# Expert weights dealt to partitions in consecutive rows, read by TensorE with a stride

**Trace summary.** One profiled execution on the slowest core, in us unless ns is written; L12 is line 12 of the kernel. 1 busy time (PEld: TensorE's weight loads), 2 busy tenths in 40 slices (PEclk: granted clock), 3 DMA queues, 4 the chain that ended last, 5 costly groups with the idle time before them and its releaser, 6 DMA issues.

```text
span 2609.3 us, 37247 instructions
## 1 busy us (share of the span) xinstructions
PE 2047.1 (78%) x13540; PEld 1574.2 (60%) x13540; DVE 1485.0 (57%) x3001; ACT 704.4 (27%) x1389; POOL 763.3 (29%) x719
## 2 busy tenths in 40 slices
PE   3968988899427897887887588499789999793991
PEld 2734645566316775666666476466668888683771
DVE  4586567755798659569479775611286123661101
ACT  2532223201433334244244343200132001320110
POOL 3650002001543435445333253500105130601002
PEclk9989899999668998999998788599699999895996
DMA  6210000111600000100000002267602010005553
GB/s 180 77 49 13 13 13 25 39 69 37 214 6 13 22 10 13 31 7 19 19 13 1 32 28 79 87 234 274 174 1 85 13 49 1 1 9 184 183 194 135
DMA packets 98788, 172.73 MB, mean 66 GB/s; under 512 B 20177, under 2 KB 62577, under 8 KB 98635
## 3 DMA queue, kind: packets, MB, share of 16 engines
q1 hardware_dynamic: 83675, 131.88, 15.3%
q0 software_dynamic: 12800, 32.85, 4.3%
q10 hardware_dynamic: 2160, 5.90, 0.6%
HBM read 134.61 MB, written 37.38 MB: 66 GB/s over the span
## 4 chain that ended last, share of the span: by engine, by line
PE 55%; DVE 27%; ACT 5%; issue 5%; DMA 2%; SPq 2%; POOL 2%; DVEq 1%; POOLq 0%; ACTq 0%
PE bank L610 12%; PE bank L611 12%; PE bank L612 12%; PE bank L606 12%; DVE WK L1764 5%; PE bank L695 3%; DVE WK L1578 3%; DVE WK L1795 3%; DVE WK L1771 2%; DVE R2t L1729 2%; ACT WK L1172 2%; PE bank L639 1%; DVE R1t L1791 1%; DVE WK L1793 1%; DVE WK L1830 1%
## 5 line engine op out<-in xcount | busy, mean ns | idle before, releaser
L610 PE MATMUL bank<-WK 125*128 125x250 f16 x800 | 230.1, 288 | 77.6 <-DVE R1t L1781 31.6
L1434 POOL TENSOR_TENSOR WK<-WK 125x250 f32<-125x250 f32 x225 | 175.1, 778 | 356.6 <-DVE WK L1771 342.9
L611 PE MATMUL bank<-WK 125*128 125x250 f16 x800 | 228.5, 286 | 0.0
L612 PE MATMUL bank<-WK 125*128 125x250 f16 x800 | 227.7, 285 | 0.0
L1764 DVE SCALAR_TENSOR_TENSOR WK<-MISC,WK 125x250 f32<-125x250 f32 x250 | 171.9, 752 | 51.8 <-ACT WK L1172 51.8
L1659 DVE TENSOR_SCALAR CTt<-CTt 125x125 f16 x416 | 125.4, 301 | 56.7 <-issue 36.2
L1437 POOL TENSOR_TENSOR WK<-WK 125x1250 f16<-125x1250 f32 x50 | 135.0, 2700 | 70.8 <-ACT WK L1155 70.8
L1660 DVE TENSOR_SCALAR R1t<-CTt,MISC 125x500 f16 x416 | 151.6, 365 | 0.0
L610 PE MATMUL bank<-CTt,RTt 128*125 128x384 f16 x360 | 120.2, 334 | 31.1 <-DVE RTt L1576 29.5
L610 PEld LDWEIGHTS bank<-WK 125*128 125x128 f16 x800 | 82.0, 102 | 98.0 <-issue 45.3
L1042 ACT ACTIVATE WK<-bank 125x512 f16<-125x512 f32 (+2 forms) x172 | 86.6, 572 | 177.3 <-PE bank L612 162.6
(11 more groups left out here) (363 smaller groups left out, 5689.0 us busy)
## 6 DMA issues: line engine op xcount, KB each, us to landing
CTt<-in_L_ffn_W_dram POOLq DMA_DIRECT2D x16, 1152.0 KB, 9.9
WK<-in_L_ffn_wi_dram SPq DMA_DIRECT2D x11, 1152.0 KB, 5.8
WK<-in_L_ffn_wo_dram SPq DMA_DIRECT2D x11, 1152.0 KB, 8.7
WK<-scr_in SPq DMA_DIRECT2D x24, 384.0 KB, 3.2
R1t<-in_L_gnn_W_dram SPq DMA_DIRECT2D x64, 128.0 KB, 2.2
WK<-in_L_mix_W_qkv_dram SPq DMA_DIRECT2D x18, 384.0 KB, 3.5
scr_in<-CTt SPq DMA_DIRECT2D x1, 6912.0 KB, 29.6
WK<-in_L_mix_w_qkv_dram SPq DMA_DIRECT2D x18, 384.0 KB, 3.2
```

The source lines that it names most:

```text
L610: nc.tensor.matmul(o, lhsT[0], rhs[0], start=first, stop=False)
L611: nc.tensor.matmul(o, lhsT[0], rhs[1], start=False, stop=False)
L612: return nc.tensor.matmul(o, lhsT[1], rhs[0], start=False, stop=last)
L1434: do(g.tensor_tensor(S, U[0:TP, 0, :] if t == 1 else S, U[0:TP, t, :], ALU.add), sem("P_sums") if t == t0 + HT - 1 else None)
```

**Old kernel.**

- median of 3 runs: 2614.15 us (2609.99 to 2617.36)
- the profiled execution: its time, its span: 2611.02 us, 2609.3 us
- busy: PE, PEld, DVE, ACT, POOL: 2047.1, 1574.2, 1485.0, 704.4, 763.3 us
- mean granted TensorE clock: 0.887
- DMA: 98788 packets, 172.73 MB; under 2 KB 62577, under 8 KB 98635
- DMA queues, share of 16 engines: q1 (SyncE) 15.3%, q0 (GpSimd) 4.3%

**Computes.**

```python
# layer 0: B = 1, S = 1250, D, F, E = 768, 384, 16, CAP = 64 (rows over the capacity pass through)
expert_in = jnp.einsum('bsec,bsd->becd', dispatch, normed)
h = jax.nn.relu(jnp.einsum('becd,edf->becf', expert_in, wi))
expert_out = jnp.einsum('becf,efd->becd', h, wo)
...
# layer 1: D, F, E = 768, 384, 8, every token to its best expert, no capacity
h = jax.nn.silu(jnp.einsum('td,edf->etf', x, W1) + b1[:, None, :])
y = jnp.einsum('etf,efd->etd', h, W2) + b2[:, None, :]
out = jnp.einsum('te,etd->td', combine, y)
```

**Modification.**

`wi`, `wo`, `W1` and `W2` are dealt to partitions in consecutive rows: partition p gets rows 6p to 6p + 5 of `wi` and `W1`, and rows 3p to 3p + 2 of `wo` and `W2`, one contiguous piece of 9216 bytes each. The contraction over the 768 features then runs over the sets k, k + 6, k + 12, ..., so the transposes of the input tile take columns with a stride of 6 elements (24 bytes). The contraction over the 384 hidden features runs over the sets f, f + 3, ..., so the stationary operand of the first matmul takes columns of `wi` and `W1` with a stride of 3 elements (12 bytes), and the bias `b1` is dealt alike. The numbers of transfers, matmuls and columns stay as they were, and so do all places and waits.

```diff
--- before.py
+++ after.py
@@ -269,6 +269,9 @@
         def kchunks(a):
             return a.rearrange("(k p) n -> p k n", p=128)
 
+        def kspread(a, k):
+            return a.rearrange("(p k) n -> p k n", k=k)
+
         def row(a):
             return a.rearrange("(a n) -> a n", a=1)
 
@@ -540,8 +543,8 @@
                 sp.dma_start(scr_out[e * CAP:(e + 1) * CAP, :], oE[e % 2][0:CAP, :]).then_inc(sem(f"out_kept{e % 2}"), 16)
 
             def weights_of(e):
-                load(wiE[e % 3], kchunks(wi[e]), f"in_we{e % 3}")
-                load(woE[e % 3], kchunks(wo[e]), f"in_we{e % 3}")
+                load(wiE[e % 3], kspread(wi[e], KD), f"in_we{e % 3}")
+                load(woE[e % 3], kspread(wo[e], F0C), f"in_we{e % 3}")
 
             weights_of(0)
             weights_of(1)
@@ -574,7 +577,7 @@
             load_pieces("wg")
             for e in range(E1):
                 with nc.allow_non_contiguous_dma(reason="columns of a short vector"):
-                    sp.dma_start(b1E[:, e, :], F1b[e].rearrange("(f p) -> p f", p=128)).then_inc(sem("in_b1E"), 16)
+                    sp.dma_start(b1E[:, e, :], F1b[e].rearrange("(p f) -> p f", f=F0C)).then_inc(sem("in_b1E"), 16)
                 load(b2row[:, e, :], F2b[e:e + 1, :].to_broadcast([128, D]), "in_b2E")
 
             sp.wait_ge(sem("scattered1"), 16 * T)
@@ -915,7 +918,7 @@
                     ps = group("einT", e, i)
                     for j in range(3):
                         k = 3 * i + j
-                        ins = nc.tensor.transpose(ps[:, j * 128:(j + 1) * 128], ein[:, k * 128:(k + 1) * 128], ident[:, :])
+                        ins = nc.tensor.transpose(ps[:, j * 128:(j + 1) * 128], ein[:, k:D:KD], ident[:, :])
                     close(ins)
                 all_emptied(pe, "einT", e, 1)
                 for d in range(2):
@@ -924,7 +927,7 @@
                     ps = group("eh", e + d)
                     for f in range(F0C):
                         for k in range(KD):
-                            ins = mm(ps[:, f * CAP:(f + 1) * CAP], wiE[b][:, k, f * 128:(f + 1) * 128], einT[:, k, d * CAP:(d + 1) * CAP], k == 0, k == KD - 1)
+                            ins = mm(ps[:, f * CAP:(f + 1) * CAP], wiE[b][:, k, f:F0:F0C], einT[:, k, d * CAP:(d + 1) * CAP], k == 0, k == KD - 1)
                     close(ins)
                     emptied(pe, "eh", e + d)
                     for i in range(2):
@@ -1002,7 +1005,7 @@
                 for i in range(2):
                     for j in range(3):
                         k = 3 * i + j
-                        ins = nc.tensor.transpose(PS[i][:, j * BLK:(j + 1) * BLK], xb[:, k * 128:(k + 1) * 128], ident)
+                        ins = nc.tensor.transpose(PS[i][:, j * BLK:(j + 1) * BLK], xb[:, k:D:KD], ident)
                 ins.then_inc(sem("block_turned"), 1)
 
             pe.wait_ge(sem("in_xb"), 16)
@@ -1016,7 +1019,7 @@
                     pe.wait_ge(sem("block_T_ready"), b + 1)
                     for f in range(F0C):
                         for k in range(KD):
-                            ins = mm(PS[2][:, f * BLK:(f + 1) * BLK], w1E[e % 2][:, k, f * 128:(f + 1) * 128], xbT[:, k, :], k == 0, k == KD - 1)
+                            ins = mm(PS[2][:, f * BLK:(f + 1) * BLK], w1E[e % 2][:, k, f:F1:F0C], xbT[:, k, :], k == 0, k == KD - 1)
                     ins.then_inc(sem("block_h"), 1)
 
                     pe.wait_ge(sem("in_xb"), b * 16 + 32)
@@ -1494,8 +1497,8 @@
             do.settle()
             split_pieces("wg")
             for e in range(2):
-                pool.dma_start(w1E[e], kchunks(F1w[e])).then_inc(sem(f"in_fe{e}"), 16)
-                pool.dma_start(w2E[e], kchunks(F2w[e])).then_inc(sem(f"in_fe{e}"), 16)
+                pool.dma_start(w1E[e], kspread(F1w[e], KD)).then_inc(sem(f"in_fe{e}"), 16)
+                pool.dma_start(w2E[e], kspread(F2w[e], F0C)).then_inc(sem(f"in_fe{e}"), 16)
             pool.wait_ge(sem("slots1"), 1)
             for t in range(T):
                 g.indirect_dma_start(scr_in1, bass.IndirectOffsetOnAxis(ap=slot1[0:TP, t:t + 1], axis=0), R2[0:TP, t, :], None,
@@ -1507,8 +1510,8 @@
 
                 do(g.tensor_tensor(tick, tick, tick, ALU.add))
                 do.settle()
-                pool.dma_start(w1E[e % 2], kchunks(F1w[e])).then_inc(sem(f"in_fe{e % 2}"), 16)
-                pool.dma_start(w2E[e % 2], kchunks(F2w[e])).then_inc(sem(f"in_fe{e % 2}"), 16)
+                pool.dma_start(w1E[e % 2], kspread(F1w[e], KD)).then_inc(sem(f"in_fe{e % 2}"), 16)
+                pool.dma_start(w2E[e % 2], kspread(F2w[e], F0C)).then_inc(sem(f"in_fe{e % 2}"), 16)
             blocks = pool.value_load(first_i[0:1, E1:E1 + 1], min_val=E1, max_val=MAXB)
             pool.wait_ge(sem("block_stored"), blocks * 16 + 16)
             do(g.tensor_tensor(tick, tick, tick, ALU.add))
```

**Outcome.** The edit cost 3.5% of the run time.

| | before | after |
|---|---|---|
| median | 2612.61 us (2609.99 to 2617.36) | 2702.84 us (2701.30 to 2705.37) |
| ratio to before | | 1.0347, 95% interval 1.033 to 1.0365 |
| span of the profiled execution | 2609.3 us | 2700.4 us |
| experts of layer 0: from the first transpose to the last matmul | 1691.9 to 1856.9, 165 us | 1690.9 to 1925.1, 234 us |
| experts of layer 1, likewise | 2409.6 to 2556.1, 147 us | 2473.0 to 2646.5, 174 us |

(The medians of this table are those of the comparison, with one more run of before than above.) The kernel became slower by 3.5%. The span grew by 91 us: 69 us in the experts of layer 0 and 27 us in those of layer 1; the rest of the program gave back about 5 us, half of it in the matmuls for the degrees behind layer 0's experts and half in the last scatter's landing, neither of which the change touches.

The account below looks back on a forecast made before the run. The prediction took TensorE, not the transfers, to bound both expert stages. It took 1 us off the one wait for weights and added nothing for strided loads: 2614 - 1 = 2613 us, range 2605 to 2638 us.

Parts of the forecast that it names:

- TensorE bounds both expert stages, the transfers do not: Expert stages: matmuls bound, 4.22 plus 4.08 us per expert in the first, 8.17 us per block in the second.
- The longer pieces take 1 us off the single wait of 3.3 us: Second expert stage: pair of weight transfers, 10.77 us, shortens by perhaps a tenth, taking 1 us off TensorE's 3.3 us wait.
- A load every 112 ns is a slow enough pace to survive a gap of 12 bytes: First matmuls of both expert stages: strided float32 loads of wi and W1, 128 columns each, keep their pace; nothing added.
- The transposes' gap of 24 bytes is the more doubtful one, up to 17 us: Transposes in both stages: if six doubled from 0.82 us, 8 pairs and 15 blocks pay 0.75 us each, 17 us total.
- The strongest way to be slower: strided loads at half pace, 145 us more, 2759 us: wi and W1 loads at half pace add 128 us, with transposes 145, so 2759; slower by over 0.3% had chance 0.38.

**Why the prediction was wrong.**

The prediction forecast no change, 2613 us with a range of 2605 to 2638; the kernel took 2702.84 us, 1.0347 times the time before.

**The cause.** The layout that gives long pieces on the way in is paid for on the way to TensorE. For wo and W2 in consecutive rows, the first matmul's weights must be read at every third float32, and these loads pace TensorE: in layer 1 one went from 112 ns to 173 ns at full clock (a granted clock of 1.00, 2.4 GHz), (10.36 - 8.17) us more for each block behind the first. In layer 0 the loads slowed down alike, 36 matmul instructions at full clock from 4.22 to 6.52 us. There, with only 64 moving columns between them, they also took TensorE's granted clock from 0.92 to 0.72 over the stage, and so slowed down matmuls that have no stride: the 12 instructions against wo went from 4.08 to 5.9 us and more. Three runs show it. With only wo, W2 and b1 dealt in consecutive rows, and so the loads of wi and W1 strided, the kernel took 2705.1 us (ratio 1.0369), the whole loss; with only wi and W1 dealt in consecutive rows, and so the transposes strided, 2612.6 us (1.0009), none of it. With the full change kept, but 128 columns moving where 64 had been in layer 0, the clock went back to 1.00 behind the first pair of experts, the unstrided matmuls to 4.08 us, and the ratio from 1.0347 to 1.0208, with the time from 2702.8 to 2663.0 us.

In sums: layer 0's experts lost 69 us, and these are 38 us of gap and 31 us of clock. The stage took 165 us before, of which 11 us were lost to stretches at the low clock level (1.2 GHz); with the wider matmuls, nearly all at full clock, it took 192 us, 38 us over the 154 that are left; and the change took 234 us, 42 us lost to the low level. Layer 1's lost 27 us: 14 x 2.2 us for the blocks at full clock and 1.5 us for the first block (7.37 us and not 5.91), 32 us, less the 5 us of the one wait for weights and the slow block behind it, which are gone.

**Point by point.**

- *TensorE bounds both expert stages, the transfers do not.* Right. It is why shorter landings were worth nothing, and why slower loads were worth their full length wherever the clock was full.
- *The longer pieces take 1 us off the single wait of 3.3 us.* Right in kind and small in size. With the long pieces of wi and W1 alone the wait fell to 2.0 us. In the full change it vanished, and so it did in a run with every piece as short as before and strided loads: once TensorE is slower, the transfers are in time. In the full change the pieces do land sooner: the median for wi went from 5.8 to 5.1 us, for wo from 8.7 to 7.9, for layer 1's weights from 9.9 to 8.9.
- *A load every 112 ns is a slow enough pace to survive a gap of 12 bytes.* This is the step that failed. No row stood behind it: the trace of before has no strided load, and the rate at which unstrided data is read does not tell what a gap costs. Measured in this kernel, 36 loads took 4.22 us with no gap and 4.44 us with 8 bytes in layer 0, and in layer 1 112 ns each with no gap, 173 ns with 12 bytes and 220 ns with 24. The Trainium skill, page "SBUF — State Buffer", section on the DMA port swizzle, says that SBUF has lines of 16 bytes, and that reads run at full bandwidth with at least two hits on a line. By that page's two-hit rule a gap of 8 bytes has two reads in every line and would be free, 24 bytes has one read in every line, and 12 bytes leaves the line in three steps of four; the runs agree in that order, with 5% to pay at 8 bytes. The same paragraph says that four float32 is how far one can stride for free; at three float32 the measured 173 ns against 112 ns disagrees, and the measurement decides.
- *The transposes' gap of 24 bytes is the more doubtful one, up to 17 us.* The wrong way round. Their medians as the profile has them went from 141 to 236 ns for the load, but the six of a block went from 0.82 to 0.94 us, and they run beside the Silu, whose wait in the chain stayed at 0.62 to 0.63 us. In layer 0 three of the six stand in the chain, and they went from 0.49 to 0.62 us, about 1 us over the 8 pairs. The run with this gap and no other took the time of before.
- *The strongest way to be slower: strided loads at half pace, 145 us more, 2759 us.* The mechanism was named and its sum was too large: the pace fell to 112 / 173 = 0.65, not to a half. With the measured costs at full clock the sum would have been 16 x 2.3 and 15 x 2.2 us, 70 us and not 128. What the prediction left out altogether, and so put at nothing without a reason, is the clock, which is 31 us of the 91 that the span grew by. It was in sight: in the trace of before some experts of layer 0 run partly at the low level already, and one such group of 36 instructions takes 5.55 us and not 4.22.

The likeliest rival after the result was that the long pieces themselves, landing in SBUF while TensorE reads, slow it down. The run with the long pieces of wi and W1 and no strided loads of them (1.0009), and the one with short pieces alone and strided loads (220 ns a load) both speak against it.

Not settled: whether the cost of a gap follows the 16-byte lines or merely grows with the gap, since both give the order that was measured; why a transpose's load suffers less from 24 bytes (0.94 against 0.82 us for six) than a matmul's load does (220 against 112 ns), and why the run with only wi and W1 dealt in consecutive rows had a little less clock in layer 0 than before (0.87 against 0.92).

**What to carry to other kernels.**

Before a layout is changed for the sake of a transfer, see which engine reads the tile next and with what step. A transfer that nobody waits for has nothing to give, and the float32 weight loads here, with 64 or 128 columns behind each, had no slack at full clock: at 12 bytes between weights they cost 54% more. Where TensorE is paced by its loads, read the granted clock of the stage too; slower loads can take it down and with it matmuls that the change never touched. Dealing wi and W1 in consecutive rows, which put the gap into transposes that run mostly beside ScalarE, was free here; dealing wo and W2 so, which put the gap into the weight loads, cost everything.

**What the runs showed of the hardware that was not expected.**

- More work on TensorE made the kernel faster: with twice the moving columns between the same strided loads the granted clock of a stretch of layer 0's experts went from 0.76 to 1.00 and the kernel from 2702.8 to 2663.0 us. The loads went on 173 ns apart, as with 64 columns, so the added columns were hidden behind them.
- The cost of a gap in float32 weight loads of 128 columns is not a matter of gap or no gap: at full clock 5% at 8 bytes, 54% at 12 bytes, 96% at 24 bytes.
- At the low clock level a gap of 12 bytes cost nothing: the first expert's 36 instructions in layer 0 took 7.93 us before and after, with 213 ns from load to load. The cost of the gap and that of the clock do not add up instruction by instruction.
- A load's duration in the trace and its pace are two things: the strided loads of layer 1 are some 264 ns long but come every 173 ns, and the transposes' loads, 236 ns long, came six in 0.94 us. The chain's sums give the pace.
